# Three layers on eight cores: first rows and weights of a stage fetched beside the end of the stage ahead, conversions moved

### What does this kernel compute?

```python
x = x + block_attn(layernorm(x))          # q, k, v: 1024 wide; causal in blocks of 128; @ W_out.T + b_out
f = layernorm(x)
for l in range(2):
    h = shift_token(f)                    # second half of the columns from the row before
    q, k, v = split(h @ wqkv[l])          # 8 heads of 64
    q, k = rotary_xpos(l2norm(q) * qs, l2norm(k) * ks)
    f = f + local_attention(q, k, v) @ wo[l]      # window 512, with the window before
    h = layernorm(shift_token(f)) * g + b
    a, gate = split(h @ w1[l] + b1[l])    # 2730 each
    f = f + (a * gelu(gate)) @ w2[l] + b2[l]
x = x + f
```

### What was edited?

- The first eight transposed row blocks of an attention, and four of its tables, are loaded during the last group of the stage ahead, into SBUF that both stages share; so are its weights. TensorE no longer waits for transfers at the start of a stage, only for the engines; the other engines still wait for all transfers but the early ones.
- The loads, statistics and normalisation of the MLP's first group are woven into the last group of the attention ahead. The MLP's weight loads are issued at its start, ahead of everything else on ScalarE's queue.
- In layer 0, parts 0 and 1 of `w1` are no longer converted through DRAM: a casting DMA on GpSimd's queue puts them straight into SBUF, part 0 at the last group of attention 0 (before: a load from the bf16 copy two groups earlier) and part 1 at the start of MLP 0.
- The remaining conversions of layer 0 (`w1` parts 2 and 3, `w2`) all run beside attention 0, none beside the block attention.
- In the attentions the store of a finished row (`step_s`) is issued a step later than its addition, behind the transposition of the next rows.

```diff
@@ build
             def phase(fn, *a):
                 marks = [(s, s.count) for s in self.esem.values()]
-                marks += [(s, s.count) for s in self.dslots.values()]
+                moved = [(s, s.count) for n, s in self.dslots.items() if n not in early]
                 for e in ENGINES:
-                    p.waits(e, [m for m in marks if m[1] > 0])
+                    p.waits(e, [m for m in marks + (moved if e != "tensor" else []) if m[1] > 0])
@@ load_w1
+        if ("w1", li, part) not in self.narrowed:
+            return self.dma("gpsimd", t, self.inp["fw1p"][li][:, lo:hi].rearrange("(g p) n -> p g n", p=128),
+                            f"w1d_{part}", need=need)
@@ new
+    def mlp_rows(self, m, gi):
...
+        for i, j in enumerate(m.groups[gi]):
+            k = gi * 4 + i
+            if k == 0:
+                load(0)
+                yield 600
+            if k + 1 < len(m.blocks):
+                load(k + 1)
+            yield 10
+            b, h = self.xa[k % 2], self.hb[i]
+            t = self.row_stats(b.t, self.mst, self.mmv, i, b.full + m.last)
...
+            a = self.norm_rows(h.t, b.t[:], self.mnm, self.mrs, i, [sc, ng] + h.free)
...
+    def attn_rows(self, b_lo, groups, need):
+        srcb, toks = (self.xfb, self.xfb_tok) if b_lo == 0 else (self.xlb, self.xlb_tok)
+        for g in groups:
+            for j in range(4 * g, 4 * g + 4):
+                T = self.xT[j % 8]
+                T.full = self.turned(T.t.rearrange("p (g w) -> p g w", g=8), srcb[j * 128:(j + 1) * 128, :],
+                                     f"xt{j % 8}", list(need) + T.free + toks[j] + (toks[j - 1] if j > b_lo else []))
...
@@ phase1
-        jobs = [("w1", 0, 0), ("w1", 0, 1), ("w2", 0, 0), ("w2", 0, 1), ("w1", 0, 2), ("w1", 0, 3)]
-        self.pieces = itertools.chain(*[self.narrow(*job) for job in jobs])
...
-            weave(paced(main(g), self.pieces, 8), 17 + (9 if g else 0), side, 4 * 1250.0)
+            if g == NG - 1:
+                self.attn_rows(0, [0, 1], [rel[-1]])
+            weave(main(g), 17 + (9 if g else 0), side, 4 * 1250.0)
@@ attn, step_p
-            dst_tok[j] = dma("sync", dst[j * 128:(j + 1) * 128, :], b.t[:], f"st{j % 4}", need=ev)
+            b.sums = ev
+
+        def step_s(g, i):
+            j = groups[g][i]
+            b = xres[j % 4]
+            dst_tok[j] = dma("sync", dst[j * 128:(j + 1) * 128, :], b.t[:], f"st{j % 4}", need=b.sums)
             b.free = [dst_tok[j]]
@@ attn, side
                 if 1 <= i <= np_:
                     seq.append(step_o(gp, i - 1))
+                if 3 <= i <= np_ + 2:
+                    seq.append(step_s(gp, i - 3))
@@ attn, groups
-        load(first)
-        if li > 0:
-            self.wa_tok = self.load_attn_weights("scalar", li, ())
         t_wq, t_wo = self.wa_tok
-        pieces = self.pieces
-        load(first + 1)
+        jobs = [("w1", 0, 2), ("w1", 0, 3), ("w2", 0, 0), ("w2", 0, 1)] if li == 0 else []
+        pieces = itertools.chain(*[self.narrow(*job) for job in jobs])
+        tables(first + 1)
...
-            if g == NG - 3:
-                self.w1a_tok = self.load_w1("sync", li, 0, self.w1a[:].rearrange("p (g n) -> p g n", g=8))
+            if g == NG - 1:
+                done = [(self.esem[e], self.esem[e].count) for e in ("tensor", "gpsimd")]
+                self.w1a_tok = self.load_w1("sync", li, 0, self.w1a[:].rearrange("p (g n) -> p g n", g=8), done)
...
-            weave(scores(g), m_cost, side(g + 1, g - 1), s_cost)
+            beside = side(g + 1, g - 1)
+            if g == NG - 1:
+                beside = paced(beside, self.mlp_rows(m_next, 0), 1)
+            weave(scores(g), m_cost, beside, s_cost)
@@ mlp
+            ahead = not final and gi == len(groups) - 1
+            if ahead:
+                up_done = hT[gi % 2].free
+                wq = self.load_wqkv("scalar", li + 1, up_done)
+                self.attn_rows(b_lo, [1, 2], up_done)
             for _ in down(gi):
                 yield 1
+            if ahead:
+                self.wa_tok = [wq, self.load_wo("scalar", li + 1, h3.free)]
...
-        first = prep(0)
-        next(first)
-        next(first)
-        load_weights(state["ld"])
-        for _ in first:
+        load_weights(())
+        for _ in prep(0):
             pass
```

More of the change, by code:

```diff
@@ L102, in __init__ @@
         self.sums = None
+class Rows:
+    def __init__(self, b_lo, src, src_tok, final):
+        self.b_lo = b_lo
+        self.src = src
+        self.src_tok = src_tok
+        self.final = final
+        self.blocks = list(range(b_lo, NB))
+        self.groups = [self.blocks[i:i + 4] for i in range(0, len(self.blocks), 4)]
+        self.done = {}
+        self.last = []
 def sap(t, off, pairs):
@@ L247, in narrow, with load_wqkv, load_wo @@
             yield 1
[L249 to L256, removed]
+    def load_wqkv(self, queue, li, need):
+        return self.dma(queue, self.wA[:, 0:12288].rearrange("p (g n) -> p g n", g=8),
+                        self.sqkv[li].rearrange("(g p) n -> p g n", p=128), "wa0",
+                        need=list(need) + [self.narrowed["qkv", li, 0]])
+    def load_wo(self, queue, li, need):
+        return self.dma(queue, self.wA[:, 12288:16384].rearrange("p (g n) -> p g n", g=4),
+                        self.swo[li].rearrange("(g p) n -> p g n", p=128), "wa1",
+                        need=list(need) + [self.narrowed["wo", li, 0]])
     def load_w1(self, queue, li, part, t, need=()):
         lo, hi = W1CUT[part] * 256, min(W1CUT[part + 1] * 256, W1C)
+        if ("w1", li, part) not in self.narrowed:
+            return self.dma("gpsimd", t, self.inp["fw1p"][li][:, lo:hi].rearrange("(g p) n -> p g n", p=128),
+                            f"w1d_{part}", need=need)
         return self.dma(queue, t, self.sw1[li][:, lo:hi].rearrange("(g p) n -> p g n", p=128), f"w1_{part}",
@@ L280, in build @@
             self.w1a = sbg("w1a", [128, 8 * 1280], BF16)
+            self.xT = [Buf(self.w1a[:, i * 1024:(i + 1) * 1024]) for i in range(8)]
+            self.tabr = [Buf(self.w1a[:, 8192 + i * 512:8704 + i * 512].bitcast(F32)) for i in range(4)]
+            self.xa = [Buf(sbg(f"xa{i}", [128, D])) for i in range(2)]
+            self.hb = [Buf(self.wA[:, 8192 + i * 1024:9216 + i * 1024]) for i in range(4)]
+            self.mst = sbg("mst", [128, 96])
+            self.mmv = sbg("mmv", [128, 8])
+            self.mnm = sbg("mnm", [128, 4])
+            self.mrs = sbg("mrs", [128, 4])
+            self.st_n = 0
+            self.st_used = {}
+            early = {"w1_0", "w1d_0", "wa0", "wa1"}
+            for i in range(8):
+                early |= {f"xt{i}", f"tb{i}", f"xa{i}a", f"xa{i}b", f"xa{i}c"}
             self.narrowed = {}
@@ L298, in pps @@
                         return Buf(pes.enter_context(nc.psum_tensor(name, shape, dt)).ap())
-                    self.st_n = 0
-                    self.st_used = {}
                     self.sb = psb
@@ L303, in phase @@
                     fn(*a)
+            m1 = Rows(4, self.xasp, self.xa_tok, False)
+            m2 = Rows(OWN_B, self.xbsp, self.xb_tok, True)
             phase(self.phase1)
[L306 to L309, removed]
+            phase(self.attn, 0, 0, 4, self.xfsp, self.xf_tok, self.xasp, self.xa_tok, m1)
+            phase(self.mlp, 0, m1, self.xlsp, self.xl_tok)
+            phase(self.attn, 1, 4, 4, self.xlsp, self.xl_tok, self.xbsp, self.xb_tok, m2)
+            phase(self.mlp, 1, m2, None, None)
             p.waits("gpsimd", self.y_tok)
@@ L314, in row_stats @@
     def row_stats(self, x, st, mv, i, need):
+        k = (id(st), self.st_n % 8)
         o = 12 * (self.st_n % 8)
-        used = self.st_used.get(self.st_n % 8)
+        used = self.st_used.get(k)
         t1 = self.op("vector", "bn_stats", st[:, o:o + 6], x[:, 0:512], need=list(need) + [used])
@@ L320, in row_stats @@
         t3 = self.op("vector", "bn_aggr", mv[:, 2 * i:2 * i + 2], st[:, o:o + 12], need=[t1, t2])
-        self.st_used[self.st_n % 8] = t3
+        self.st_used[k] = t3
         self.st_n += 1
@@ L356, in norm_rows, with load @@
                        ALU.add, ALU.mult, need=need)
+    def mlp_rows(self, m, gi):
+        op = self.op
+        def load(k):
+            b = self.xa[k % 2]
+            b.full = self.shifted("sync", b.t, m.src, m.src_tok, m.blocks[k], m.final or k > 0, f"xa{k % 2}",
+                                  b.free)
+        hs = []
+        for i, j in enumerate(m.groups[gi]):
[8 more added lines that the diff above has]
+            t = self.row_stats(b.t, self.mst, self.mmv, i, b.full + m.last)
+            sc = self.inv_sqrt(self.mrs[:, i:i + 1], self.mmv[:, 2 * i + 1:2 * i + 2], 1e-5, ALU.add,
+                               self.mhalf[:, 0:1], [t])
+            ng = self.neg_mean(self.mnm[:, i:i + 1], self.mmv[:, 2 * i:2 * i + 1], 1, [t])
+            a = self.norm_rows(h.t, b.t[:], self.mnm, self.mrs, i, [sc, ng] + h.free)
+            b.free = [a, t]
```

(92 more changed lines are left out.)

### What did one profiled run look like?

The page is one execution under the profiler, slowest core; times in us unless marked ns, Lnnn a source line. Parts: engine busy times, 40 slices in busy tenths (PEclk is TensorE's granted clock), DMA queues, the critical chain, the costliest instruction groups (busy, mean ns, idle before and its releaser), DMA issues.

```text
span 3746.3 us, 53269 instructions; the slowest of 8 cores (3719.2 to 3746.3 us)
## 1 busy us (share of the span) xinstructions
PE 3251.4 (87%) x19394; PEld 1578.0 (42%) x19394; DVE 1260.9 (34%) x2239; ACT 868.8 (23%) x1324; POOL 1091.6 (29%) x991
## 2 busy tenths in 40 slices
PE   6878885888864999999999968898489999999998
PEld 2434342444432444444444524444234444444445
DVE  2355443444432223222232224544232222222221
ACT  1211111555530111111111115555211111111111
POOL 4255545443311222221222124433021221212212
PEclk9987897999986999999999989999789999999999
DMA  9755568786646332444323254556552111222112
GB/s 162 150 151 157 165 167 170 122 167 156 162 126 216 87 86 69 94 100 99 80 69 85 65 131 113 139 140 156 176 171 85 68 68 65 77 85 68 68 49 70
DMA packets 343633, 433.93 MB, mean 116 GB/s; under 512 B 208850, under 2 KB 243922, under 8 KB 342354
## 3 DMA queue, kind: packets, MB, share of 16 engines
q1 hardware_dynamic: 291138, 327.23, 30.0%
q0 software_dynamic: 38736, 70.27, 12.4%
q10 hardware_dynamic: 13504, 33.03, 2.7%
HBM read 303.30 MB, written 173.02 MB: 127 GB/s over the span
## 4 chain that ended last, share of the span: by engine, by line
PE 70%; DMA 11%; DVE 5%; issue 4%; POOL 3%; SPq 2%; ACTq 2%; ACT 2%; DVEq 0%; POOLq 0%
PE m_pu L61 31%; PE m_pd L61 17%; PE a_pr L61 10%; PE a_sc L61 4%; PE p_yp L61 4%; DMA p_x<-xin 3%; SPq L61 2%; ACTq L61 2%; PE a_av L61 2%; DMA a_oT<-a_ot 2%; DMA m_xa<-xasp 1%; DMA swo<-fwo 1%; DMA m_xa<-xbsp 1%; ACT a_pT L61 1%; DVE p_st L61 1%
## 5 line engine op out<-in xcount | busy, mean ns | idle before, releaser
L61 PE MATMUL m_pu<-wA,m_w1b 128*128 128x512 bf16 (+3 forms) x4752 | 981.2, 367 | 0.0
L61 PEld LDWEIGHTS m_pu<-wA,m_w1b 128*128 128x128 bf16 x4752 | 462.6, 98 | 491.7
L61 ACT ACTIVATE wA<-m_pu,m_b1c 128x512 bf16<-128x512 f32 (+5 forms) x396 | 262.5, 663 | 1686.8 <-PE m_pu L61 1557.5
L61 PE MATMUL m_pd<-m_w,m_h 128*128 128x512 bf16 x2208 | 503.6, 379 | 0.0
L61 PE MATMUL a_pr<-wA,a_xT 128*128 128x512 bf16 x1744 | 428.5, 387 | 48.0 <-DMA a_xT<-xfb 21.5
L61 ACT ACTIVATE a_pT<-a_sc,a_nb 128x1024 bf16<-128x1024 f32 (+1 forms) x344 | 364.0, 1102 | 311.3 <-PE a_sc L61 311.3
L61 DVE SCALAR_TENSOR_TENSOR m_h<-m_pu,m_b1c,wA 128x512 bf16<-128x512 f32 (+3 forms) x288 | 206.3, 721 | 619.5 <-ACT wA L61 619.5
L61 PE MATMUL m_pu<-wA,w1a 128*128 128x512 bf16 (+3 forms) x1440 | 320.3, 385 | 52.5 <-DVE m_h L61 50.9
L61 PEld LDWEIGHTS m_pd<-m_w,m_h 128*128 128x128 bf16 x2208 | 213.1, 98 | 243.7
L61 POOL TENSOR_TENSOR m_rs<-m_rs,mhalf 128x1 f32<-128x1 f32 x69 | 39.4, 572 | 882.2 <-DVE m_rs L61 882.2
L61 DVE TENSOR_TENSOR a_t<-a_pr,a_tm 128x512 f32<-128x512 f32 x288 | 185.4, 686 | 317.1 <-ACT a_sq L61 263.4
(11 more groups left out here) (91 smaller groups left out, 2784.1 us busy)
## 6 DMA issues: line engine op xcount, KB each, us to landing
p_x<-xin SPq DMA_DIRECT2D x39, 512.0 KB, 10.8
xfsp<-p_xf SPq DMA_DIRECT2D x39, 512.0 KB, 2.9
a_xr<-xfsp SPq DMA_DIRECT2D x35, 512.0 KB, 6.2
xasp<-a_xr SPq DMA_DIRECT2D x35, 512.0 KB, 3.1
m_xr<-xasp SPq DMA_DIRECT2D x35, 512.0 KB, 6.0
xlsp<-m_xr SPq DMA_DIRECT2D x35, 512.0 KB, 3.1
a_xr<-xlsp SPq DMA_DIRECT2D x35, 512.0 KB, 6.2
xbsp<-a_xr SPq DMA_DIRECT2D x35, 512.0 KB, 3.0
```

The source lines that it names most:

```text
L61: ins = getattr(h, meth)(*args, **kw)
```

### What were the times without the change?

| | |
|---|---|
| Time, median of 3 runs | 3776.53 us (3756.59 to 4103.58) |
| Time of the profiled execution | 3747.91 us, span 3746.3 us |
| Spans of the 8 cores | 3719.2 to 3746.3 us |
| TensorE busy | 3251.4 us, 87% |
| VectorE, ScalarE, GpSimd busy | 34%, 23%, 29% |
| Block attention | to about 583 us |
| Attention 0 | about 588 to 1119 us |
| MLP 0 | about 1123 to 2189 us |
| Attention 1 | about 2194 to 2690 us |
| MLP 1 | about 2694 us to the end |

### What was expected?

The prediction took TensorE, busy for 87% of the span, as the bound, with gains only from its gaps. Stage meetings 57, store 25, block attention 20, minus 8, gave 94 us off about 3760: 3667 us, range 3622 to 3712.

### Faster or slower?

Change in run time: -3.0%.

The kernel after took 3652.98 us (median of 3 runs, 3650.34 to 3661.82), against 3776.53 us before: the ratio is 0.9704, with a 95% interval of 0.9632 to 0.9776. That lies in the predicted range, and the change is faster by over 2%. The kernel before was timed again beside the experiments: 11 undisturbed executions took 3734.52 to 3757.88 us. So 3776.53 us is on the high side, and the gain is probably nearer to 90 or 100 us than to the 124 us between the two medians; the slowest cores of the two profiled executions are 86 us apart. The profiled execution took 3661.82 us, with a span of 3660.3 us on its slowest core; the cores lie between 3614.6 and 3660.3 us.

What follows compares the result with a forecast made beforehand.

Steps and rivals of the forecast that it cites:

- a gain has to come from its gaps: Whole kernel: TensorE is busy 87% of the span; most gaps touched lie where stages meet, giving about 57 us.
- The starts of the MLPs: Attention to MLP: weights issued sooner, one of five transfers off ScalarE's queue; about 24 us saved, second MLP about 9 us.
- about 8 us: First attention: loss of about 8 us from more conversions and a cast beside its last group.
- The order of the store: Attentions: store behind the next turning frees SyncE's queue; a bit over a quarter of TensorE's 89.2 us wait goes, 25 us.
- The conversions: Block attention: rows land sooner without conversions, about 20 us saved; first attention: more conversions and a cast, about 8 us lost.
- The starts of the attentions: Into both attentions: turned rows at hand end waits of 21.5 and 21.4 us; estimated 10 and 14 us saved.
- The predicted way to a time that is not shorter: Late part 1 costs 30 us at first MLP; slowed turnings cost 3 to 6 us in some 17 groups; about 3775 us.

### Why was the prediction right in its number and wrong in half of its reasons?

**The main cause of the outcome is one the prediction did not name: in the MLPs each row block is now loaded one block ahead.** With that alone taken away, the kernel took 3670.92 us instead of 3624.48 (both with copies in place of the attentions' transposing DMAs), 46 us more, all of it in the MLPs. Before, VectorE met the statistics of the next group's first row right after its load was issued, waited 5 to 7 us for it, and the products behind it kept PSUM tiles from TensorE: 2 to 4 us idle in each of 14 groups, whose period is now 114.0 us and was 116 to 119. The step that failed was the first: "a gain has to come from its gaps, and most of those that the change touches lie where stages meet". Stages whose slices nearly all read 9 still had about 3% of idle time in them (4 of 118 us in a group), and they stood in the list of TensorE's waits: 16 for `m_h`, 50.9 us in total, of which 39 us in these 14. The diff showed the reordered load too: it was taken as part of moving the first rows.

**The starts of the MLPs: 33 us predicted, about 0 found.** The prediction said that a stage's beginning is short of rows and weights, and had 24 us for MLP 0 and 9 us for MLP 1, from rows at hand and weights issued sooner. From the first constants to the resumed up-projection it did become shorter, 62.4 to 47.5 us and 51.3 to 38.0 us. But the fetch was not free where it was put: in the last group of the attention VectorE waited for the first row block (34.8 us in attention 0, 15.7 us in attention 1), and the attention's own evictions, which free TensorE, queued behind it. With the rows and weights put back to the start of the MLP, the kernel took as long as with them ahead (ratios of 0.9660 and 0.9661 to the kernel before, with an interval of about 20 us on their difference). The step that failed priced only what the move took away, and called the rest "about 8 us" together with the conversions. The size for MLP 0's start was off as well: it assumed that ScalarE would be free sooner with one transfer fewer, but its queue was held for 43.3 us by the two halves of `w2`, against 38.8 us for all five transfers before.

The Trainium skill, in "DMA: Bandwidth & Descriptors", section "Rules for kernel authors", says: "Issue the DMA early, do compute, wait on its semaphore late". The traces agree on both sides of it: a row block loaded one block ahead costs no wait, and a load issued just ahead of the instruction that needs it, on an engine that others wait for, cost TensorE 16 us in attention 1 and 35 us in attention 0. The same page, in "Queues, rings and completion order", says that each DMA engine takes turns between the queues that have work for it, and works through one queue's descriptors in order. The traces fit: a row block landed in about 6 us in the middle of a stage, and about 13 us after its issue in attention 1, behind 2.6 MB of weights on its own queue.

The 34.8 us of attention 0 are not the same load beside other traffic. There the first row block comes in three transfers, one of 127 pieces, and over 30 us passed until the last landed, for the first 25 us beside a cast that reads 5.2 MB. When the cast had landed, the wait went on for 8 us at a DMA share of 0.07, about one engine of 16. In the kernel before the same three transfers, with no weight load under way, held VectorE for 14.7 us. So a good part of this wait looks like the form of the transfer, and the rest like the cast beside it. No run changed the form, and none left the last group without a weight load, so this division stays an inference.

**The order of the store: 25 us predicted, 35 to 39 us found with copies.** The mechanism was the predicted one. SyncE's queue held the next turning (a transposing transfer) behind a store that waited for an addition; TensorE's wait for the turned output fell from 89.2 to 31.1 us. With the store put back alone, in the kernel with copies, that wait rose from 26.6 to 75.7 us and the span of the slowest core from 3617.4 to 3652.4 us. About two thirds of the wait went, not "a bit over a quarter". What the prediction left out is that a part comes back: the wait for the turned q rose from 46.6 to 88.8 us in the change itself, and fell from 68.8 to 43.2 us when the store was put back in the kernel with copies. In the change the two waits together fell by 16 us only, so in the kernel with transposing DMAs the term may be well under the 35 us; it was not measured there. Why the later store delays q's transfer was not followed up.

**The conversions: 20 us saved against 8 us lost predicted, 28 against 20 found.** With them put back alone, the block attention took 27.7 us longer, attention 0 12.6 us and MLP 0 7.9 us less, and the time rose by 7 to 14 us. The net of the two terms, 12 us, was right. The predicted mechanism was at work: without conversions beside them the input rows landed sooner (median on the slowest core 8.8 us instead of 11.2), VectorE's wait for them fell from 126.5 to 107.0 us between 120 and 540 us, and TensorE's wait behind VectorE from 40.0 to 23.6 us. The prediction did not name a second part: TensorE's granted clock rose. By medians over the cores it was 0.93 of full speed in this stage instead of 0.91, that is more time at 2.4 GHz and less at 1.2 GHz, and TensorE was idle for 13 us less and busy for 10 us less with the same matmuls. That shorter gaps raised the clock fits these numbers but was not tested by itself.

**The starts of the attentions: 10 and 14 us predicted from transposed rows at hand, not measured alone.** From the first constants to the first residual load it took 109.9 and 89.6 us before and takes 104.3 and 76.1 us after. But the transposed rows for attention 1 go through the queue ahead of MLP 0's last residual rows, and TensorE waited 13.7 us for one of those. The net of this part was not measured.

**The sum.** What the single runs show adds up to 46 + 37 + 0 + 10 = 93 us (rows one block ahead, store, starts of the MLPs, conversions), against 83 us between the kernels before and after with copies, and 112 us for the change itself (0.0296 of 3776.53, give or take 27). Parts taken back one at a time need not add up, so the agreement of the 93 us with the predicted 94 us shows nothing. The number came out right by luck: a missed 46 us and an undersized term stood in for 33 us that did not come. (94 off 3760 is 3666, not the 3667 of the prediction; this changes nothing.) The predicted way to a time that is not shorter, turnings slowed in every group by conversions and late weights, was seen only in part: the second to fourth groups of attention 0 took 0.6 to 2.0 us longer, attention 0 as a whole 14.7 us, and TensorE waited for no weights in the MLPs.

### What carries over to other kernels?

An engine that works in order and waits for a fresh load stops everything behind it, and its own row in the profile shows no shortage of time. So look, in the stage with the highest busy share, for a short wait that returns once per group, and load one step ahead there: it was worth more than the visible dips between stages. When work is moved beside the end of the stage ahead, price it there: what else is on the DMA queues at that moment, and which instructions come behind the one that waits. A queue that carries both stores and loads for the critical path should issue the store late enough that its data are there; then look at the waits for every load on that queue, since here a part of the gain went to the next one.

### What did the runs show of the hardware that was not expected?

A row block (512 KB) in one transfer landed in about 6 us in the middle of a stage and 13 us after its issue behind a plain load of 2.6 MB on its own queue. A row block in three transfers, one of them of 127 pieces of 2 KB, held VectorE for 14.7 us with no weight load under way, for 27.2 us behind a plain load of 2.6 MB on its own queue, and for 34.8 us beside a casting DMA that reads 5.2 MB. In a stretch of the last of these, with the cast landed, the DMA share was 0.07 at 25 GB/s; at that rate 127 x 2 KB take 10 us, an estimate.

ScalarE, which issued two weight loads of 2.9 MB each behind others, could not start its first activation for 43.3 us: issuing a large transfer was not free for an engine that also computes. The last of the small constants of an MLP, issued at the same moment as its weights, took 19 us to land in MLP 0 and 11 us in MLP 1, against 4 to 5 us before.
